# The bias row of an output projection, added to the residual by VectorE instead of GpSimd

**Profile.** The page is one execution under the profiler, slowest core; times in us unless marked ns, Lnnn a source line. Parts: engine busy times, 40 slices in busy tenths (PEclk is TensorE's granted clock), DMA queues, the critical chain, the costliest instruction groups (busy, mean ns, idle before and its releaser), DMA issues.

```text
span 2152.4 us, 36083 instructions; the slowest of 8 cores (2130.7 to 2152.4 us)
## 1 busy us (share of the span) xinstructions
PE 2027.5 (94%) x13088; PEld 1154.4 (54%) x13088; DVE 1294.9 (60%) x1730; ACT 886.5 (41%) x1294; POOL 110.9 (5%) x189
## 2 busy tenths in 40 slices
PE   2789999999999999998899999999999999999997
PEld 1556766666675757554444444444444444444443
DVE  3535555555554545665684875847748578486682
ACT  3645555555554555552441431513405235042230
POOL 1100000000000000122000000000000000000000
PEclk9999999999999999999899999999999999999998
DMA  7539303030303020523520110101102012011113
GB/s 200 178 51 171 78 17 60 2 60 2 60 1 60 1 40 2 232 82 138 200 74 15 60 60 28 63 28 59 60 15 74 30 45 74 13 62 44 45 40 137
DMA packets 26307, 143.11 MB, mean 66 GB/s; under 512 B 3856, under 2 KB 3984, under 8 KB 16528
## 3 DMA queue, kind: packets, MB, share of 16 engines
q0 software_dynamic: 10288, 59.78, 12.2%
q1 hardware_dynamic: 15120, 80.75, 10.7%
q10 hardware_dynamic: 720, 0.19, 0.0%
HBM read 159.57 MB, written 23.07 MB: 85 GB/s over the span
## 4 chain that ended last, share of the span: by engine, by line
PE 83%; DVE 8%; issue 5%; ACT 2%; DMA 1%; SPq 0%; DVEq 0%; POOL 0%; ACTq 0%; POOLq 0%
PE HALF L848 25%; PE HALF L914 18%; PE PJ L763 14%; PE PJ L746 10%; PE TP L684 3%; PE SC L781 3%; PE PJ L728 3%; PE OP L795 2%; DVE HBUF_l L1139 2%; ACT XTM_l L1272 1%; PE SC L728 1%; DVE KS_l L1006 1%; PE SC L763 1%; PE TP L672 1%; PE SC L746 1%
## 5 line engine op out<-in xcount | busy, mean ns | idle before, releaser
L914 PE MATMUL HALF<-DDG_l,HBUF_l 128*128 128x512 bf16 x1792 | 393.9, 383 | 0.0
L1294 ACT COPY PS_l<-TP 128x512 bf16<-128x512 bf16 (+3 forms) x400 | 217.2, 548 | 317.7 <-PE TP L684 311.7
L763 PE MATMUL PJ<-XHF_l,W_l 128*128 128x512 bf16 (+1 forms) x1424 | 333.3, 370 | 11.4 <-DVE KS_l L1006 5.7
L848 PE MATMUL HALF<-Z_l,S_l 128*128 128x448 bf16 x1536 | 319.9, 359 | 0.0
L914 PEld LDWEIGHTS HALF<-DDG_l,HBUF_l 128*128 128x128 bf16 x1792 | 176.8, 99 | 215.4 <-issue 18.8
L1239 DVE TENSOR_TENSOR YS_l<-YS_l,HALF 128x2048 f32<-128x2048 f32 (+1 forms) x57 | 128.2, 2250 | 255.2 <-PE HALF L914 255.2
L746 PE MATMUL PJ<-W_l,XHF_l 128*128 128x256 bf16 x1888 | 235.8, 275 | 6.7 <-DVE KS_l L1006 4.6
L848 PE MATMUL HALF<-YF_l,S_l 128*128 128x448 bf16 x1024 | 218.8, 357 | 20.5 <-DVE TG_l L1168 16.9
L848 PEld LDWEIGHTS HALF<-Z_l,S_l 128*128 128x128 bf16 x1536 | 152.6, 99 | 146.1 <-issue 2.0
L1039 DVE TENSOR_REDUCE STAT<-SC 128x1 f32<-128x1280 f32 (+6 forms) x112 | 211.8, 1891 | 11.5
L746 PEld LDWEIGHTS PJ<-W_l,XHF_l 128*128 128x128 bf16 x1888 | 178.5, 99 | 30.6 <-issue 10.9
(11 more groups left out here) (88 smaller groups left out, 2147.4 us busy)
## 6 DMA issues: line engine op xcount, KB each, us to landing
RGU_l<-u_blob SPq DMA_DIRECT2D x64, 512.0 KB, 3.4
W_l<-f_blob POOLq DMA_DIRECT2D x24, 1024.0 KB, 9.5
XT_l<-x_full SPq DMA_DIRECT2D x16, 1024.0 KB, 9.1
RDN_l<-u_blob POOLq DMA_DIRECT2D x64, 256.0 KB, 3.6
wo_bf<-f_blob POOLq DMA_DIRECT2D x1, 8192.0 KB, 59.4
WO_l<-wo_bf SPq DMA_DIRECT2D x4, 2048.0 KB, 8.3
YT_l<-x_full SPq DMA_DIRECT2D x7, 1024.0 KB, 4.9
y_res<-YT_l SPq DMA_DIRECT2D x7, 1024.0 KB, 4.0
```

The source lines that it names most:

```text
L763: mm = e.matmul(bank[:, 0:width], w[:, c * 256 + a * 128: c * 256 + (a + 1) * 128], B.XHF[:, c * R.tk + lo: c * R.tk + lo + width], start= ...
L848: mm = e.matmul(bank_of(R, n, bank), w[:, c * 128:(c + 1) * 128], x[c], start=(c == 0 and not more), stop=(c == 7), skip_group_check=more)
L914: mm = e.matmul(half[:, d:d + 512], B.HBUF[:, c2 * R.tq + j * 128: c2 * R.tq + (j + 1) * 128], B.DDG[:, c2 * 2048 + d:c2 * 2048 + d + 512] ...
L1294: e.copy(B.PS[:, g0 * 128:(g0 + gn) * 128], TP[g % 2][:, 0:gn * 128]).then_inc(tp_cp, 1)
```

**Old kernel.**

- time, median of 3 runs: 2147.56 us (2145.92 to 2147.77)
- the profiled execution: its own time, span of its slowest core: 2153.95 us, 2152.4 us
- spans of the odd cores 1, 3, 5, 7: 2145.5, 2152.0, 2152.0, 2152.4 us
- spans of the even cores 0, 2, 4, 6: 2134.4, 2130.7, 2147.4, 2151.8 us
- busy on core 7: TensorE, VectorE, ScalarE, GpSimd: 2027.5, 1294.9, 886.5, 110.9 us
- core 7 from 910 to 930 us: TensorE, VectorE, GpSimd busy: 19.24, 12.37, 5.31 us of 20

**Reference program.**

```python
x = x + _L0_attn_ref(_layernorm(x, axis=-1), ...)   # ends in: return out @ Wo + bo
x = x + _L0_ffn_ref(_layernorm(x, axis=-1), ...)    # 8-bit weights, silu(g) * u, down projection
```

**Modification.** VectorE makes the addition of the bias row to the whole tile when it comes to the tile's first unit, after that unit's product is there and before its eviction. GpSimd no longer makes it; it takes the roots of the second norm as before, and waits for all of these additions before it loads weights into the memory that `BOBC` shares.

```diff
-        e.wait_ge(d_row, 16)
-        for t in range(R.nq):
-            e.wait_ge(d_y[t % 2], 16 * (t // 2 + 1))
-            e.tensor_tensor(B.YT[t % 2][:, :], B.YT[t % 2][:, :], BOBC[:, :],
-                            ALU.add).then_inc(res_ok, 1)
-            if t:
-                root(R.nk + t - 1)
+        for t in range(R.nq - 1):
+            root(R.nk + t)
+        e.wait_ge(res_ok, R.nq)
         e.dma_start(out=B.RDN[:, :], in_=dn_src(0)).then_inc(d_dn, 16)
...
                 if d == 0:
+                    if j == 0:
+                        e.wait_ge(d_row, 16)
+                    e.wait_ge(d_y[j % 2], 16 * (j // 2 + 1))
+                    e.tensor_tensor(Y[:, :], Y[:, :], BOBC[:, :], ALU.add
+                                    ).then_inc(res_ok, 1)
                     e.wait_ge(res_ok, j + 1)
```

**Outcome.** New time over old: 1.0065, so slower.

| | before | after |
|---|---|---|
| time, median | 2147.56 us of 5 runs (2145.92 to 2152.51) | 2164.34 us of 5 runs (2161.58 to 2164.89) |
| ratio, 95% interval | | 1.0065 (1.0054 to 1.0077) |
| spans of the even cores in the profiled run | 2134.4, 2130.7, 2147.4, 2151.8 us | 2134.3, 2136.2, 2137.7, 2136.2 us |
| spans of the odd cores in the profiled run | 2145.5, 2152.0, 2152.0, 2152.4 us | 2162.8, 2155.9, 2157.0, 2158.1 us |

The account below looks back on a forecast made before the run. TensorE was taken to set the pace in the output projection, with VectorE emptying its banks. Four waits of +2.25 us on the odd cores gave 2147.6 + 9.0 = 2156.6 us; forecast 2156.5 us, between 2152 and 2162.

Parts of the forecast that it names:

- The wait becomes about 2.7 us, +2.25 us in each of four tiles, +9.0 us: Odd cores, output projection, tiles 0 to 3, one bank: TensorE's 0.43 us wait for the first unit's eviction grows by VectorE's addition.
- TensorE has no pause in which to get its time back: Same tiles: VectorE catches up in its own pauses after the addition, but TensorE cannot, so each 2.25 us stays lost.
- the sum of 9.0 us: Odd cores, tiles 0 to 3: +2.25 us of TensorE waiting in each of four tiles, added to 2147.6 us.
- Tiles 4 to 6 have free banks: Odd cores' later tiles rotate over three projection banks, so the additions there mostly fill VectorE's pauses.
- Some 1.3 us come back: VectorE's 128x1024 bf16 sum, 2.03 us beside GpSimd's addition against 0.69 us next, speeds up; delay at the last tiles uses that up.
- should lose less: Even cores have two banks in this stage, so the addition should cost them less than the odd cores; no size given.
- the odd cores' loss reaches the time: Three odd cores stand within 0.4 us of the slowest, so their +9 us lengthens the kernel to 2156.6 us.
- The way to the other side: Without GpSimd's additions VectorE regains 1.3 us in each of seven tiles, TensorE's waits hide: about 2139 us; chance of faster 0.05.

**Why the prediction was right in direction and short in size.**

The main cause is that the new addition stands between a product and the eviction of the only PSUM bank that an odd core has for its tiles 0 to 3. TensorE had waited there for 0.39 to 0.45 us per tile; now it waited 2.80 to 3.14 us, and then, in 14 of 16 cases, ran the next 16 products in 5.0 to 5.3 us instead of 3.61, because its clock fell. With the same addition on VectorE moved behind the eviction, the time went back to that of the kernel before (ratio 0.9993, 0.9983 to 1.0003), where the change had cost a ratio of 1.0065.

- **"The wait becomes about 2.7 us, +2.25 us in each of four tiles, +9.0 us": right.** Measured were waits of 2.80 to 3.14 us and, over the whole stage, 9.6 us more. The addition took 2.28 us against the assumed 2.25, and in tile 1 of core 7 the eviction started 0.46 us after its end.
- **"TensorE has no pause in which to get its time back", and the sum of 9.0 us: the step that failed is the sum, which lacks a term.** It took the pace behind the wait to be unchanged. On core 7 all four long waits were followed by a unit mostly at the lower clock (means of 0.74 and 0.58 in the halves of the first), and these slow units cost 6.6 us more; over the four odd cores the term was 4.5 to 6.6 us. With TensorE given 1.34 us of useless transposes in the wait, 15 of 16 units took 3.61 us, and the ratio was 1.0034 (1.0020 to 1.0048): the standing alone is then worth about 7 us and the clock another 0.0031 x 2147.56 = 6.7 us, a rough figure, since it is the difference of two ratios that are each known to about 0.0013. In the trace of core 7 the two terms are 9.6 and 6.6 us, together 16.2 us, where the stage grew by 16.0; on the four odd cores it grew by 13.8 to 16.0 us.
- **Forecast 2156.5 us, range 2152 to 2162 us.** The median, 2164.34 us, lies above the range; by the ratio, 1.0065 x 2147.56 = 2161.5 us, it lies at its upper end. The missing term is about the difference.
- **"Tiles 4 to 6 have free banks": right.** With VectorE adding in these tiles alone, TensorE waited 2.9 us for evictions, against 3.3 before, and the ratio was 0.9997 (0.9987 to 1.0007).
- **"Some 1.3 us come back" from a VectorE no longer slowed by GpSimd: the slowing was real, the gain nearly nothing.** The sum that took 2.03 us beside GpSimd's addition (2.03 to 2.08 us on the four odd cores) takes 0.67 to 0.68 us with no GpSimd addition beside it. The Trainium skill, "GPSIMD Engine Reference", section 1, Specifications, states that GpSimd shares its memory interfaces with VectorE and that VectorE instructions with two inputs in SBUF contend for them; the two durations agree. But the stretch from the first eviction to the last got only 0.5 us shorter with the late additions on VectorE, since TensorE did not wait for that sum.
- **The even cores, with two banks, "should lose less", and the odd cores' loss reaches the time: right.** The mean span of the even cores grew by 2.0 us, that of the odd ones by 13.0 us; the waits for evictions of core 0 grew from one of 0.4 us to one of 1.8 us. The odd cores stood alike before the change, with mean spans of 2145.6 to 2146.8 us. No run gave the odd cores a second bank for tiles 0 to 3; the even cores are the nearest to that.
- **The way to the other side, that GpSimd's additions slow VectorE in every tile and that the waits hide in other waits, did not happen:** before the change, evictions beside GpSimd's addition took 0.69 us on core 7 as elsewhere, and only that one sum was slowed; and on core 7 the stage grew by 16.0 us, about the sum of its terms.

**What to carry to other kernels.**

Between a product and the release of the bank that the next product needs, every instruction is on the path, however idle its engine is on the average (here VectorE, busy 61% of the span); put behind the release it can be free, as here, where only the order of two instructions was worth 14 us. When a new wait of TensorE is priced, the pace of the work behind it belongs to the price: look in the trace for the same unit behind a short and behind a long wait. Splitting such work into smaller pieces ahead of each release can keep the clock and still not save time, if each piece finds a wait of its own: with the addition in quarters the units kept 3.61 us, but the waits summed to 15.4 us and the time was 2167.57 and 2167.97 us.

**What the hardware showed that was not expected.**

- On the four odd cores of the changed kernel, stands of 2.80 to 3.14 us were followed by 16 products in 4.97 to 5.30 us in 14 cases of 16, and by 3.61 us in the other two, both behind a stand of 2.83 us. Behind stands of up to 1.32 us such units took 3.61 us throughout. With 1.34 us of transposes ahead of a stand of 1.63 to 1.97 us, 15 of 16 took 3.61 us and one, behind 1.97 us, 5.30 us. A stand of 2.01 us in the attention work just ahead of this stage was also followed by a lower clock (0.69 from 884 to 889 us on core 7 of the changed kernel). So the length of the stand alone does not tell it; what else does is open, and no run varied it by itself.
- The fall of the clock came within a stand or shortly after it: of the four on core 7, three came 0.5 to 1.2 us after the products had resumed and one about 0.2 us before. In the first, the granted clock was 1.00 during the stand, 0.74 in the first and 0.58 in the second 2.5 us of the unit behind it, and 1.00 again after that.
- A row of transposes does not scale by its count from a short row: attention's rows of 1, 2, 3 and 4 transposes of 128x128 took 0.22, 0.28, 0.33 and 0.39 us, so 0.05 to 0.06 us for each further one, and 21 in a row took 1.34 us. The estimate of 2.2 us for 21 had multiplied a time for four.
